# Audio tower on one core: the last product of each mixer layer in another PSUM bank, and a start with split loads, squares on VectorE and queries over two banks

## The chip, the cores and the metric

The kernel runs on one core of a Trainium2 chip. Times are microseconds of device time of one launch. A core has TensorE (PE, matmuls and transposes, writing to PSUM), VectorE (DVE), ScalarE (ACT), GpSimd (POOL) and SyncE (SP), which here only issues DMAs. PSUM has eight banks of 512 fp32 numbers per partition. The engines run their own instruction streams in order and meet through semaphores: an instruction adds to a semaphore when it is done, another waits until the semaphore has reached a count.

## The reference, cut to what matters

64 sequences of 375 frames with 128 features go through three parts: a recurrent mixer, an attention and a mixture of experts.

```python
# mixer: 4 layers
z_list = [tanh(abs(core[0]) * X * X)]
for i in range(4):
    X = tanh(X @ W_in[i] + b_in[i])
    z_list.append(tanh((abs(core[i + 1]) * X * X) @ W_out[i] + b_out[i]))
h = mean(z_list); h = mean over pairs of frames        # 187 tokens for a sequence
# attention: 8 heads, on n = layernorm(h)
scores = n @ Q[head] @ n.T; w = softmax(scores)
h = h + (w @ n) @ V[head], heads side by side
# experts: on n = layernorm(h), the best of 8 for each token, and a shared one
h = h + w2[e] @ (silu(w1[e] @ n) * (w3[e] @ n)) + sw2 @ gelu(sw1 @ n)
```

## The kernel before, in words

The features lie on the 128 partitions, the tokens run along the free dimension. Two sequences make a pair, of 2 x 374 frames (374 used of 375) and 2 x 187 tokens; there are 32 pairs. The pair loop is a software pipeline written out by hand: in turn `it` the mixer works on pair a = it + 2, the pooling, the first layer norm and the query products on b = it + 1, scores, softmax and the weighted sums on c = it, the rest of the attention, the second layer norm and the store on d = it - 1, and the choice of experts and the sorting on e = it - 2. Each engine has its own `step` with 12 steps n = 0 to 11, and the order of the calls in it is the order of its instructions. `iterations` (lines 101 to 110) writes the turns -2 to 3 and 28 to 33 out one by one, with counts known when the kernel is built; the turns 4 to 27 are a loop on the engine, two turns in a pass, and there the counts for which an instruction waits come from a register. The text calls these listed turns and counted turns.

**The mixer.** For one pair it is 16 products on PE (`mixer`, line 1011), u = 4 i + 0 to 3 for layer i: 0 and 1 are the two sequences' inner products (with W_in), 2 and 3 the outer ones (with W_out, on the squares). ScalarE turns each into a tanh (line 615): "xl" after an inner product, "z" after an outer one. GpSimd squares xl (line 511) and adds up z (line 551). Step n of PE holds product u = 4 (n div 3) at the beginning of a step with n mod 3 = 0 and 4 (n div 3) + 1 at its end; 4 (n div 3) + 2 in the middle of the next step; 4 (n div 3) + 3 near the beginning of the third. For pairs from 2 on all sixteen write the same bank, `mix_ps`, so `mix_free` (line 289) makes product u wait until ScalarE has read product u - 1. For pairs 0 and 1 the odd products write the bank `pT0_ps`, which nothing else uses yet. In the trace `mix_ps` and `b_ps` are the two halves of side_ps; pT0_ps, pT1_ps, pv_ps and d_ps all appear as bank.

**The weighted sums.** `weighted` (line 1108) makes 32 narrow matmuls into `pv_ps` at n = 9 (group 0) and at n = 3 of the next turn (group 1). VectorE copies the result out in steps 10 and 4 (`weighted_copy`, lines 786 and 787), and those two stretches are all that pv_ps is used for in the loop.

**The queries.** For each head, `queries` (line 1044) makes a product in two parts (lines 1053 and 1054) into `b_ps`, and VectorE copies it to "wide" (line 781). One bank holds one head, so head j waits for the copy of head j - 1. Head 0 follows the transposes of the normed rows (`normed_T`, at the end of step 5) and ScalarE's copy of them (line 642).

**The layer norm of pair b.** VectorE pools pairs of frames (line 775), PE transposes (line 1032), ScalarE copies to h_raw (line 638), VectorE makes the statistics (lines 746 and 749), GpSimd the root (lines 521 and 523), VectorE the normed rows (line 892).

**The start.** SP's queue issues W_in whole (line 356), the input of pair 0 whole (line 357), then the attention's and the experts' weights; ScalarE's queue issues the core vector, W_out and the two biases, and ScalarE waits for both biases before its first tanh. GpSimd does all squares, also the square of the input (line 530).

After the pair loop come the shared expert and the routed experts in tiles of 128 tokens; the change does not touch them.

Of the kernel before, what the change touches and what calls it, by code (L numbers as in the profile page):

```python
# [37 lines left out]
ALU = mybir.AluOpType  # L38
# [15 lines left out]
LAYERS = 4  # L54
# [58 lines left out]
def tiles(eng, step, ready=None):  # L113


    for t in range(LISTED):
        step(t, t, 0)
    if ready:
        ready()
    with eng.Fori(1, TILES // LISTED - 1) as turn:  # L120
        for n in range(LISTED):
            step(turn * LISTED + n, n, turn)
    for t in range((TILES // LISTED - 1) * LISTED, TILES):
        step(t, t % LISTED, t // LISTED)

# [20 lines left out]
def tower(nc, xT, w_in, b_in, w_out, b_out, core, q_w, v_w, gate_w, w1, w3, w2, sw1, sw2, out):  # L146
    ctx = ExitStack()
    with ctx:
# [136 lines left out]
        def mix_bank(a, u):  # L285

            return pT0_ps if isinstance(a, int) and a < 2 and u % 2 else mix_ps

        def mix_free(a, u):

            return a * 16 + u - (1 if isinstance(a, int) and a < 2 and u > 0 else 0)
# [27 lines left out]
        def probs_T_bank(n):  # L319
# [8 lines left out]
            "mixer_weights", "biases", "core_loaded", "attn_weights", "expert_weights", "shared_weights",  # L328
# [26 lines left out]
        def _(sp):  # L355
            sp.dma_start(w_in_sb[:, :, :], w_in).then_inc(s["mixer_weights"], 16)
            sp.dma_start(xin[:, :, :], xT[:, 0:2 * FRAMES].rearrange("p (a n) -> p a n", a=2)).then_inc(s["xin_loaded"], 16)
# [116 lines left out]
        def _(gp):  # L474
# [38 lines left out]
            def step(it, par):  # L513
                a, b, d, e = it + 2, it + 1, it - 1, it - 2
                for n in range(STEPS):
                    i, m = divmod(n, 3)
                    if runs(a) and m == 0:
                        square(a, i, 0)
# [5 lines left out]
                    if runs(a) and m == 0:  # L524
                        square(a, i, 1)
                    if runs(a) and n == 1:
                        wait(gp, s["xin_loaded"], a * 16 + 16)
                        wait(gp, s["z0_act"], a * 2)
                        for h in range(2):
                            gp.tensor_tensor(x_sq[:, h, :], xin[:, h, :], xin[:, h, :], ALU.mult)\  # L530
                              .then_inc(s["x_squared"], 1)
# [183 lines left out]
        def _(dve):  # L715
# [52 lines left out]

            def pool(b, h):
# [8 lines left out]
            def qx_copy(b, j, p):  # L778
                wait(dve, s["qx_mm"], b * 8 + j + 1)
                src = b_ps[:, 0:COLS].rearrange("p (b n) -> p b n", b=2)  # L780
                dve.tensor_copy(qx[p][:, j // 2, :, HALF * (j % 2):HALF * (j % 2) + HALF], src).then_inc(s["qx_ok"], 1)  # L781
# [69 lines left out]
            def step(it, par):  # L851
                b, c, d, e = it + 1, it, it - 1, it - 2
                for n in range(STEPS):
                    hp, m = divmod(n, 3)
                    q, two = (d, 3) if hp == 0 else (c, hp - 1)
                    if isinstance(it, int) and (it, n) in ADDED:
# [151 lines left out]
        def _(pe):  # L1008
            pe.wait_ge(s["mixer_weights"], 16)

            def mixer(a, u):
                i, outer, h = u // 4, (u // 2) % 2, u % 2
                wait(pe, s["mix_act"], mix_free(a, u))
                if outer:
# [4 lines left out]
                else:  # L1019
                    if i == 0:  # L1020
                        wait(pe, s["xin_loaded"], a * 16 + 16)
                    w, rhs = w_in_sb, (xin if i == 0 else xl[i - 1])
# [21 lines left out]
            def queries(b, j, p):  # L1044
# [4 lines left out]
                else:  # L1049
                    wait(pe, s["qx_ok"], b * 8 + j)  # L1050
                out = b_ps[:, 0:COLS].rearrange("p (b n) -> p b n", b=2)
# [56 lines left out]
            def weighted(q, g, p):  # L1108
# [4 lines left out]
                wait(pe, s["oT_ok"], q * 2 + g)  # L1113
                for half in range(2):
# [60 lines left out]
            def step(it, par):  # L1175
                a, b, c, d, e = it + 2, it + 1, it, it - 1, it - 2
                for n in range(STEPS):
# [27 lines left out]
                    if n == 3 and runs(d):  # L1205
                        weighted(d, 1, 1 - par)
                    if n == 6 and runs(d):
                        wait(pe, s["next_ok"], d)
                        heads_T(d, 1)
                    if n >= 7 and runs(b):  # L1210
                        queries(b, n - 6 + (n > 9), 1 - par)
                    if n == 9 and runs(c):
                        weighted(c, 0, par)
                    if m < 2 and runs(a):
                        mixer(a, 4 * hp + 1 + m)
                    if n == 5 and runs(b):
                        normed_T(b)
                    if n in (6, 9) and runs(b):
                        queries(b, 0 if n == 6 else 4, 1 - par)
# [107 lines left out]
```

## Time and profile before

| | us |
|---|---|
| median of 3 runs (1582.54 to 1582.65) | 1582.59 |
| the profiled execution | 1582.0 |
| its span, first to last instruction | 1580.2 |

| engine | busy us | share of the span |
|---|---|---|
| PE | 1547.0 | 98% |
| weight loads (PEld) | 1285.6 | 81% |
| DVE | 1031.3 | 65% |
| ACT | 931.6 | 59% |
| POOL | 875.1 | 55% |

The table of slices cuts the span in 40 parts: PE is busy at 60% in the first of them and at 90% or more in all that follow but the last, which has 70%. The granted clock of PE is 0.998 of full speed over the span. The chain that ended last lies on PE for 94% of the span. A record of a matmul takes longer than the distance to the next one, since matmuls are pipelined; distances between starts say what one costs. A mixer product in fp32 is two records of each kind: two weight loads and two matmuls.

### The profile page before, as it was taken

Reading aid. Unit: us, or ns where it says so; the run is one execution under the profiler, and the core shown is the slowest. Engines: PE = TensorE matmul, PEld = TensorE weight load, DVE = VectorE, ACT = ScalarE, POOL = GpSimd, SP = SyncE. Lnnn points to the kernel's source line nnn. Section 1 sums busy time; section 2 is a strip of 40 time slices with the busy share of each in tenths; the row PEclk is TensorE's granted clock in tenths of the full one; section 3 lists DMA queues with packets and bytes.
Section 4 is the critical chain, followed back from the end, with each engine's and each line's share of the span. In section 5 each row is a group of like instructions: output and inputs, shape, how many; then the busy total and the mean of one; then the engine's idle time right before and its main releaser. Section 6 shows DMA issues by size and latency. Waiting matters only on the chain.

```text
span 1580.2 us, 39761 instructions
## 1 busy us (share of the span) xinstructions
PE 1547.0 (98%) x11469; PEld 1285.6 (81%) x11470; DVE 1031.3 (65%) x2918; ACT 931.6 (59%) x2131; POOL 875.1 (55%) x1095
## 2 busy tenths in 40 slices
PE   6999999999999999999999999999999999999997
PEld 2688777788778788778878877888778799999997
DVE  2467777777777777777777777777430137777775
ACT  4566666666666666666666666665433345555553
POOL 6556666666566666566666566662220016666665
PEclk9999999999999999999999999999999999999999
DMA  3001000001100001100001100001274323333332
GB/s 126 11 15 41 26 26 29 26 24 34 34 24 24 29 24 34 34 24 24 29 24 31 37 24 24 28 18 56 62 234 145 108 65 47 47 48 48 47 47 28
DMA packets 87842, 71.59 MB, mean 45 GB/s; under 512 B 10081, under 2 KB 79201, under 8 KB 87649
## 3 DMA queue, kind: packets, MB, share of 16 engines
q1 hardware_dynamic: 69328, 57.48, 12.5%
q0 software_dynamic: 17872, 13.01, 5.7%
q8 instruction: 36, 0.59, 0.2%
q10 hardware_dynamic: 576, 0.27, 0.1%
q14 instruction: 30, 0.24, 0.1%
HBM read 39.28 MB, written 32.10 MB: 45 GB/s over the span
## 4 chain that ended last, share of the span: by engine, by line
PE 94%; DVE 2%; POOL 1%; issue 1%; ACT 1%; DMA 0%; POOLq 0%; SPq 0%; ACTq 0%; DVEq 0%
PE side_ps L1023 21%; PE score_ps L1084 15%; PE side_ps L1053 7%; PE bank L1263 6%; PE score_ps L1263 6%; PE bank L1171 5%; PE bank L1104 5%; PE side_ps L1054 3%; PE bank L1118 3%; PE bank L1275 3%; PE side_ps L1275 3%; PE score_ps L1155 3%; PE side_ps L1155 3%; PE bank L1122 2%; PE bank L1105 2%; PE bank L1028 2%
## 5 line engine op out<-in xcount | busy, mean ns | idle before, releaser
L511 POOL TENSOR_TENSOR sq<-xl 128x374 f32<-128x374 f32 x256 | 206.4, 810 | 226.1 <-ACT xl L615 225.5
L865 DVE TENSOR_REDUCE neg_max<-score_ps 128x2 f32<-128x374 f32 x378 | 204.7, 542 | 155.9 <-PE score_ps L1084 152.2
L1084 PE MATMUL score_ps<-xnT,wide 128*128 128x187 f32 x1512 | 305.3, 324 | 0.0
L1084 PEld LDWEIGHTS score_ps<-xnT,wide 128*128 128x128 f32 x1512 | 244.3, 188 | 38.8 <-issue 0.6
L1023 PE MATMUL side_ps<-sq,w_out_c 128*128 128x374 f32 x496 | 206.0, 497 | 5.9 <-POOL sq L511 5.0
L615 ACT ACTIVATE xl<-side_ps,b_in_sb 128x374 f32<-128x374 f32 x248 | 142.1, 573 | 115.8 <-PE side_ps L1023 114.1
L551 POOL TENSOR_TENSOR z_sum<-z_sum,z 128x374 f32<-128x374 f32 x192 | 185.2, 977 | 41.6 <-ACT z L615 41.6
L781 DVE COPY wide<-side_ps 128x374 f32<-128x374 f32 x256 | 139.6, 545 | 104.6 <-PE side_ps L1054 98.5
L615 ACT ACTIVATE z<-side_ps,b_out_sb 128x374 f32<-128x374 f32 x248 | 142.5, 575 | 102.0 <-PE side_ps L1023 102.0
L587 POOL DMA_INDIRECT out_rows<-h_raw,tile_ids x76 | 118.3, 1557 | 78.9 <-DVE h_raw L997 65.4
L650 ACT ACTIVATE wide<-score_ps,neg_max 128x187 f32<-128x187 f32 x378 | 136.5, 415 | 42.1 <-DVE neg_max L865 42.1
L1053 PE MATMUL side_ps<-xnT,q_sb 128*128 128x256 f32 x512 | 156.1, 386 | 3.0 <-DVE wide L781 2.4
L1023 PE MATMUL side_ps<-xl,w_in_sb 128*128 128x374 f32 x372 | 158.0, 506 | 0.5
L563 POOL DMA_INDIRECT sorted_rows<-rows,place_i x96 | 98.6, 1027 | 94.0 <-DVE place_i L827 53.9
L650 ACT ACTIVATE prob<-score_ps,neg_max 128x187 f32<-128x187 f32 (+1 forms) x378 | 136.4, 414 | 23.6 <-DVE neg_max L865 23.3
L581 POOL CAST tile_ids<-z 128x1 int32<-128x1 f32 x101 | 76.9, 762 | 125.7 <-DMA z<-sorted_rows 101.3
L625 ACT ACTIVATE pT<-bank 128x374 f32<-128x374 f32 x128 | 62.1, 485 | 105.0 <-PE bank L1105 104.9
L1053 PEld LDWEIGHTS side_ps<-xnT,q_sb 128*128 128x128 f32 x512 | 89.6, 190 | 41.7 <-DVE wide L781 9.9
L1054 PEld LDWEIGHTS side_ps<-xnT,q_sb 128*128 128x128 f32 x512 | 96.8, 189 | 13.7
L1263 PE MATMUL bank<-xn,up_w 128*128 128x128 f32 x808 | 106.8, 275 | 0.0
L1263 PE MATMUL score_ps<-xn,up_w 128*128 128x128 f32 x808 | 106.7, 275 | 0.0
L1263 PEld LDWEIGHTS bank<-xn,up_w 128*128 128x128 f32 x808 | 98.3, 192 | 0.2 <-issue 0.2
(174 smaller groups left out, 3261.1 us busy)
## 6 DMA issues: line engine op xcount, KB each, us to landing
xin<-in_xT SPq DMA_DIRECT2D x32, 374.0 KB, 3.1
z<-sorted_rows SPq DMA_DIRECT2D x101, 66.0 KB, 1.8
xn2T_store<-xn2T SPq DMA_DIRECT2D x32, 187.0 KB, 2.9
sq<-xn2T_store SPq DMA_DIRECT2D x31, 192.0 KB, 2.5
h_store<-rows SPq DMA_DIRECT2D x32, 128.0 KB
wide<-in_w SPq DMA_DIRECT2D x16, 256.0 KB, 3.7
w_sb<-in_w SPq DMA_DIRECT2D x1, 2048.0 KB, 9.3
h_store<-rows SPq DMA_DIRECT2D x32, 59.0 KB
```

Source lines behind the costliest of these rows:

```text
L511: gp.tensor_tensor(sq[i][:, h, :], xl[i][:, h, :], xl[i][:, h, :], ALU.mult).then_inc(s["squared"], 1)
L551: gp.tensor_tensor(z_sum[:, h, :], left[:, h, :], right[:, h, :], ALU.add)\
L587: gp.indirect_dma_start(out, bass.IndirectOffsetOnAxis(ap=tile_ids[n % RES][:, :], axis=0), res[n % RES][:, :], None, bounds_check=ROWS - ...
L615: act.activation(dst[:, h, :], mix_bank(a, u)[:, 0:FRAMES], ACT.Tanh, bias=bias[:, i:i + 1])\
L650: e = act.activation(prob[hp % 2][0:score_rows(n), row, half * HALF:half * HALF + TOK], scores_in(c, n)[:, t, :], ACT.Exp, bias=neg_max[0: ...
L781: dve.tensor_copy(qx[p][:, j // 2, :, HALF * (j % 2):HALF * (j % 2) + HALF], src).then_inc(s["qx_ok"], 1)
L865: dve.tensor_reduce(neg_max[0:score_rows(n), n % 4, :], scores_in(c, n), AX.X, ALU.max, negate=True)\
L1023: pe.matmul(mix_bank(a, u)[:, 0:FRAMES], w[:, i, :], rhs[:, h, :], start=True, stop=True)\
L1053: pe.matmul(out[:, :, main:main + 128], q_sb[:, j, :], mains_of(xnT[p][:, :]), start=True, stop=True)
L1054: pe.matmul(out[:, :, tail:tail + M1], q_sb[:, j, :], tails_of(xnT[p]).rearrange("p (b n) -> p b n", b=2), start=True, stop=True)\
L1084: v = pe.matmul(out[:, t, :], q, xnT[p][:, half * HALF:half * HALF + TOK], start=True, stop=True)
L1263: m = pe.matmul(up_ps[2 * i + n % 2][:, c * 128:c * 128 + 128], up_w[n % SLOTS][:, i, c * 128:c * 128 + 128], xgT[n % 2][:, :], start=True ...
```

## The change

In the steady state (pairs 2 to 31) the products 3, 7, 11 and 15 of a pair write pv_ps in place of mix_ps. Product u with u mod 4 = 3 then waits for ScalarE's reading of the one before it in pv_ps, four products back (count u - 3), and for VectorE's copy of the weighted sums (`oT_ok`); the first product of a layer waits for product u - 2 instead of u - 1; the weighted sums wait until ScalarE has read the last product in pv_ps ahead of them (product 11 for group 0, product 3 for group 1).

At the start: W_in's first layer and the input of each sequence of pair 0 are loads of their own, and the rest of W_in comes behind them. The squares of xl of pairs 0 and 1 are made by VectorE, at the beginning of steps 0, 3, 6 and 9, ahead of what it does there. The queries of pair 0 with j = 1, 3, 5 write pT1_ps, and those up to j = 6 wait for the copy two back; the transposes of the normed rows of pair 0 move from step 5 to step 6, behind product 9, and its first query from step 6 to step 7.

```diff
+def squared_by_dve(pair):
+    return isinstance(pair, int) and 0 <= pair < 2
...
         def mix_bank(a, u):
-            return pT0_ps if isinstance(a, int) and a < 2 and u % 2 else mix_ps
+            if isinstance(a, int) and a < 2:
+                return pT0_ps if u % 2 else mix_ps
+            return pv_ps if u % 4 == 3 else mix_ps
+
+        def query_bank(b, j):
+            return pT1_ps if isinstance(b, int) and b == 0 and j in (1, 3, 5) else b_ps
 
         def mix_free(a, u):
-            return a * 16 + u - (1 if isinstance(a, int) and a < 2 and u > 0 else 0)
+            if isinstance(a, int) and a < 2:
+                return a * 16 + u - (u > 0)
+            return a * 16 + u - (3 if u % 4 == 3 else u % 4 == 0)
...
         @block.sync
-            sp.dma_start(w_in_sb[:, :, :], w_in).then_inc(s["mixer_weights"], 16)
-            sp.dma_start(xin[:, :, :], xT[:, 0:2 * FRAMES].rearrange("p (a n) -> p a n", a=2)).then_inc(s["xin_loaded"], 16)
+            sp.dma_start(w_in_sb[:, 0, :], w_in[:, 0, :]).then_inc(s["first_weights"], 16)
+            sp.dma_start(xin[:, 0, :], xT[:, 0:FRAMES]).then_inc(s["first_half"], 16)
+            sp.dma_start(xin[:, 1, :], xT[:, FRAMES:2 * FRAMES]).then_inc(s["xin_loaded"], 16)
+            sp.dma_start(w_in_sb[:, 1:LAYERS, :], w_in[:, 1:LAYERS, :]).then_inc(s["mixer_weights"], 16)
...
         @block.gpsimd   (the same condition for square(a, i, 1))
-                    if runs(a) and m == 0:
+                    if runs(a) and m == 0 and not squared_by_dve(a):
                         square(a, i, 0)
...
                         wait(gp, s["z0_act"], a * 2)
+                        if isinstance(a, int) and a == 0:
+                            gp.wait_ge(s["first_half"], 16)
...
         @block.vector
+            def square(a, i, h):
+                dve.wait_ge(s["mix_act"], a * 16 + 4 * i + h + 1)
+                dve.tensor_tensor(sq[i][:, h, :], xl[i][:, h, :], xl[i][:, h, :], ALU.mult).then_inc(s["squared"], 1)
...
             def qx_copy(b, j, p):
                 wait(dve, s["qx_mm"], b * 8 + j + 1)
-                src = b_ps[:, 0:COLS].rearrange("p (b n) -> p b n", b=2)
+                src = query_bank(b, j)[:, 0:COLS].rearrange("p (b n) -> p b n", b=2)
...
                 for n in range(STEPS):
                     hp, m = divmod(n, 3)
+                    if m == 0 and squared_by_dve(a):
+                        square(a, hp, 0)
+                        square(a, hp, 1)
...
         @block.tensor
-            pe.wait_ge(s["mixer_weights"], 16)
+            pe.wait_ge(s["first_weights"], 16)
...
             def mixer(a, u):
                 i, outer, h = u // 4, (u // 2) % 2, u % 2
                 wait(pe, s["mix_act"], mix_free(a, u))
+                if u % 4 == 3 and not (isinstance(a, int) and a < 2):
+                    wait(pe, s["oT_ok"], {3: a * 2 - 5, 7: a * 2 - 4, 11: a * 2 - 4, 15: a * 2 - 3}[u])
...
-                    if i == 0:
+                    if isinstance(a, int) and (a, u) == (0, 0):
+                        pe.wait_ge(s["first_half"], 16)
+                    elif i == 0:
                         wait(pe, s["xin_loaded"], a * 16 + 16)
+                    if isinstance(a, int) and (a, u) == (0, 4):
+                        pe.wait_ge(s["mixer_weights"], 16)
...
             def queries(b, j, p):
-                    wait(pe, s["qx_ok"], b * 8 + j)
-                out = b_ps[:, 0:COLS].rearrange("p (b n) -> p b n", b=2)
+                    wait(pe, s["qx_ok"], b * 8 + j - (1 if isinstance(b, int) and b == 0 and j < 7 else 0))
+                out = query_bank(b, j)[:, 0:COLS].rearrange("p (b n) -> p b n", b=2)
...
-            def weighted(q, g, p):
+            def weighted(q, g, p, a):
                 wait(pe, s["oT_ok"], q * 2 + g)
+                if runs(a):
+                    wait(pe, s["mix_act"], a * 16 + (12 if g == 0 else 4))
+                else:
+                    pe.wait_ge(s["mix_act"], PAIRS * 16)
...
+                    if n == 7 and isinstance(b, int) and b == 0:
+                        queries(b, 0, 1 - par)
...
-                    if n == 5 and runs(b):
+                    if runs(b) and n == (6 if isinstance(b, int) and b == 0 else 5):
                         normed_T(b)
-                    if n in (6, 9) and runs(b):
-                        queries(b, 0 if n == 6 else 4, 1 - par)
+                    if n == 6 and runs(b) and not (isinstance(b, int) and b == 0):
+                        queries(b, 0, 1 - par)
+                    if n == 9 and runs(b):
+                        queries(b, 4, 1 - par)
```

## Rows read from the trace of the kernel before

**Rows 1.** Stretches: from:to, length, then busy time (instructions) of PE, PEld, DVE, ACT, POOL.
```profile
967.82:1001.92 34.10, 34.09 (x251) 27.25 (x249) 25.14 (x77) 22.32 (x54) 21.41 (x28) 1.00 0.10 28
1001.92:1035.59 33.67, 33.65 (x251) 27.25 (x249) 25.05 (x77) 22.28 (x54) 21.49 (x28) 1.00 0.10 30
...
0.00:51.10 51.10, 34.42 (x99) 16.98 (x100) 13.28 (x44) 22.22 (x42) 33.73 (x58) 1.00 0.27 98
```

**Rows 2.** Chain of waits, a counted turn (600 to 636): start, us, what.
```profile
607.36 0.70 PE side_ps L1023 x2
...
608.73 0.90 PE side_ps L1023 x2
...
617.98 0.43 PE side_ps L1053 x2
...
622.48 0.70 PE side_ps L1053 x2
...
633.38 0.75 PE side_ps L1023 x2
```

**Rows 3.** Chain of waits, a listed turn (1001 to 1036): products 3, 7, 8.
```profile
1008.52 0.63 PE side_ps L1023 x2
...
1016.50 0.64 PE side_ps L1023 x2
...
1017.81 0.90 PE side_ps L1023 x2
```

**Rows 4.** Waits of the weight loads, 120 to 1060: us in total, times, longest.
```profile
PEld side_ps L1023 <- ACT z L615: 6.9, 28, 0.2
```

**Rows 5.** Order of time, ACT, a counted turn: start, us, line, operation, [idle before].
```profile
606.46 0.58 ACT L615 ACTIVATE z<-side_ps,b_out_sb 128x374 f32<-128x374 f32 x1
...
608.10 0.57 ACT L615 ACTIVATE z<-side_ps,b_out_sb 128x374 f32<-128x374 f32 x1 [0.68 <-PE side_ps L1023]
608.58 0.71 ACT L650 ACTIVATE prob<-score_ps,neg_max 128x187 f32<-128x187 f32 x2
```

**Rows 6.** Order of time, DVE, the same turn.
```profile
605.96 0.27 DVE L787 COPY oT<-bank 128x118 f32<-128x118 f32 x1
606.15 0.85 DVE L892 TENSOR_SCALAR xn<-h_raw,mv,rstd 128x128 f32<-128x128 f32 x3
...
619.24 2.73 DVE L907 TENSOR_SCALAR rows<-rows,mv,rstd 128x128 f32<-128x128 f32 x3
```

**Rows 7.** DMA issues, 0 to 60: times, KB each, us from issue to landing.
```profile
w_in_sb<-in_w_in SPq DMA_DIRECT2D x1, 256.0 KB, 2.8
```

**Rows 8.** Order of time, all engines, 0 to 30.
```profile
5.71 1.58 PE L1023 MATMUL side_ps<-xin,w_in_sb 128*128 128x374 f32 x2 [5.71 <-DMA xin<-in_xT]
...
7.59 0.57 ACT L615 ACTIVATE xl<-side_ps,b_in_sb 128x374 f32<-128x374 f32 x1 [1.62 <-DMA b_out_sb<-in_b_out]
...
18.73 1.58 POOL L511 TENSOR_TENSOR sq<-xl 128x374 f32<-128x374 f32 x2
...
24.69 3.78 POOL L551 TENSOR_TENSOR z_sum<-z_sum,z 128x374 f32<-128x374 f32 x4
```

**Rows 9.** Order of time, all engines, 28 to 66.
```profile
27.64 1.91 DVE L775 TENSOR_TENSOR pooled<-z_sum 128x187 f32<-128x187 f32 x2 [20.39 <-POOL z_sum L551]
...
28.42 1.80 POOL L511 TENSOR_TENSOR sq<-xl 128x374 f32<-128x374 f32 x2
...
31.07 0.49 PE L1028 MATMUL side_ps<-ident,pooled 128*128 128x128 f32 x3
...
35.59 2.02 DVE L892 TENSOR_SCALAR xn<-h_raw,mv,rstd 128x128 f32<-128x128 f32 x3 [1.36 <-POOL rstd L523]
...
36.31 0.97 POOL L551 TENSOR_TENSOR z_sum<-z 128x374 f32<-128x374 f32 x1
...
40.84 0.55 DVE L781 COPY wide<-side_ps 128x374 f32<-128x374 f32 x1 [3.22 <-PE side_ps L1054]
...
41.44 0.70 PE L1053 MATMUL side_ps<-xnT,q_sb 128*128 128x256 f32 x2 [0.64 <-DVE wide L781]
```

More of the change, by code:

```diff
@@ L327, in tower @@
         s = {n: sem(n) for n in (
-            "mixer_weights", "biases", "core_loaded", "attn_weights", "expert_weights", "shared_weights",
+            "first_weights", "first_half", "mixer_weights", "biases", "core_loaded", "attn_weights", "expert_weights", "shared_weights",
             "filled", "dummy_rows",
@@ L523, in step @@
                         gp.tensor_tensor(rstd1[:, :], ve1[:, :], minus_half[:, :], ALU.pow).then_inc(s["rstd1_ok"], 1)
-                    if runs(a) and m == 0:
+                    if runs(a) and m == 0 and not squared_by_dve(a):
                         square(a, i, 1)
@@ L851, in step @@
             def step(it, par):
-                b, c, d, e = it + 1, it, it - 1, it - 2
+                a, b, c, d, e = it + 2, it + 1, it, it - 1, it - 2
                 for n in range(STEPS):
@@ L1205, in step @@
                     if n == 3 and runs(d):
-                        weighted(d, 1, 1 - par)
+                        weighted(d, 1, 1 - par, a)
                     if n == 6 and runs(d):
@@ L1212, in step @@
                     if n == 9 and runs(c):
-                        weighted(c, 0, par)
+                        weighted(c, 0, par, a)
                     if m < 2 and runs(a):
                         mixer(a, 4 * hp + 1 + m)
-                    if n == 5 and runs(b):
+                    if runs(b) and n == (6 if isinstance(b, int) and b == 0 else 5):
                         normed_T(b)
-                    if n in (6, 9) and runs(b):
-                        queries(b, 0 if n == 6 else 4, 1 - par)
+                    if n == 6 and runs(b) and not (isinstance(b, int) and b == 0):
+                        queries(b, 0, 1 - par)
+                    if n == 9 and runs(b):
+                        queries(b, 4, 1 - par)
                     if m == 2 and runs(c):
```

## The prediction

> **What bounds the kernel now.** I read the time by stretches first, then the chain of waits inside one turn, then the start. By stretches [rows 1] one full turn of the pair loop takes 34.10 us and TensorE (PE) is busy for 34.09 of it: in the loop nothing but PE sets the time, and only what shortens PE's own sequence can help. The first 51.10 us are the opposite, PE busy for 34.42, and there chains of other engines decide. A busy PE is not a PE at its best, so the second view is the chain of waits through one turn. A mixer product is two records and costs 0.63 to 0.64 us when its weights were loaded behind the matmul before it, as in [rows 3]. In the counted loop three of a pair's sixteen products cost more [rows 2]: product 7 (607.36) 0.70, product 8 (608.73) 0.90, product 3 (633.38) 0.75. That is why the waits of the weight loads [rows 4] put 28 waits of 0.25 us (6.9 in all) on the tanh "z", one for every turn of that window. The reason is the single bank: product 8 writes the bank from which ScalarE still reads product 7 (its tanh runs from 608.10 to 608.67 [rows 5]), and the weight load is then exposed as well. In the turns written out one by one [rows 3] the same product pays the same 0.90, while products 3 and 7 pay nothing; that turn takes 33.67 [rows 1].
>
> **Main part: products 3, 7, 11 and 15 to the bank of the weighted sums (pv).** What goes: product 8 no longer needs product 7's tanh, only product 6's, which ended at 607.04 [rows 5]. It saves its late start and the exposed load: 0.90 - 0.63 = 0.27. Product 3 saves 0.75 - 0.64 = 0.11, product 7 0.70 - 0.64 = 0.06. Product 11 could save a hundredth or two, but that is lost again: behind it the query product at 622.48 starts late and costs 0.70 against the 0.43 at 617.98, because VectorE copies the query before it only after three writes of 2.73 us at 619.24 [rows 6], the end of a chain ScalarE, GpSimd, VectorE that begins at product 9. That chain keeps its length from product 9, so what PE gains between 9 and 622.48 becomes waiting. What PE gains before product 9 moves the chain with it. So a counted turn gains 0.11 + 0.06 + 0.27 = 0.44, and with the few hundredths by which later records follow more closely I take 0.47. There are 24 counted turns with a mixer pair (pairs 6 to 29): 24 x 0.47 = 11.3 us. The six listed pairs 2 to 5, 30 and 31 gain product 8 alone: 6 x 0.28 = 1.7. Together 13.0.
>
> What is late next: product 9 shares its bank with product 8 as before. Product 8's tanh comes as much earlier as product 8 ends, about 0.33 (at 609.3), and ScalarE is free for it at 609.2, behind the exponentials that begin at 608.58 and take 0.71 [rows 5], a few hundredths earlier with product 7. So product 9 meets that tanh just as it does now; the cover here is under 0.1 us.
>
> The added waits. Products 3, 7, 11, 15 wait for VectorE's copy out of pv. For product 7 that copy ends at 606.23 [rows 6], 1.1 ahead of product 7's place in the chain at 607.36 [rows 2] and, since a weight load goes some tenths ahead, about 0.6 before that. Queued behind product 7 on PE are the transposes of the normed rows, so a late copy would hold the layer norm chain. The weighted sums wait for the tanh of product 3 or of product 11; products 4 and 12, which stand ahead of them on PE, wait for the same two tanh today, so these waits are met before PE comes to them. For products 3, 11 and 15 the copy lies further back than for product 7, or (15) is made behind the query copy that PE itself feeds. I cost all six added waits at nothing; the bounds are zero and, if each broke the pull-ahead of the weights as the tanh wait breaks it at product 8, 0.27 each.
>
> The Trainium skill, Perfetto Trace Analysis, "Identifying Dependency Chains", says that an instruction that waits on several engines may get separate semaphore instructions put ahead of it. No row of the page shows those instructions. By that rule product 7, which would then wait on three engines, could lose its pull-ahead; the sum by it is the slower rival below.
>
> **The start.** First loads: PE's first product at 5.71 waits for the whole input and could start near 3.7 (my estimate: the queue's first load, 256 KB, lands 2.8 us after its issue [rows 7], which comes within the first microsecond, and some 250 KB of the new order suffice). But ScalarE's first tanh at 7.59 is released by the load of the biases [rows 8], which does not move, so of the 2 us only the second product counts: the second tanh comes about 0.5 earlier. First squares: GpSimd takes about 0.8 each (1.58 for two at 18.73 [rows 8]); VectorE copies the same 374 columns in 0.55, its sum of 187 pairs takes 0.96 (1.91 for two at 27.64 [rows 9]). I take 0.55, bounds 0.55 and 1.5 (0.96 after a blocked half microsecond). Each of pair 0's four layers has the first square in its chain (0.26 less) and the second behind it; from layer 2 GpSimd's running sums delay the squares too (those at 18.73 follow such a sum). I take 0.3, 0.3, 0.8 and 0.6: 2.0. Pair 1's first squares wait at 28.42 behind four sums of 3.78 us [rows 8, 9]; freed of the squares these sums end some 2.5 earlier (two squares of 0.8 gone from their front, and the 1 us that pair 0 has gained), and VectorE squares without them, but it does so before it pools: the pooled transposes at 31.07 come at about 28.3, 2.8 earlier in all. From there the layer norm chain keeps its length: VectorE's three writes of 2.02 at 35.59 stay [rows 9], and the squares of the second layer now stand ahead of its statistics, which GpSimd's free time pays back. First queries: each second one no longer waits for VectorE's copy (0.64 idle at 41.44, and so again at 48.01, each with its weight load exposed [rows 9]); of the stretch up to pair 2's first product at 51.10 two such waits go, 2 x (0.64 + 0.1), 1.5 us. One new stall appears: query 5 waits for copy 3, which VectorE makes only after pair 1's squares of layer 3, and that takes a part back. Net 1.2. Sum of the start: 2.8 + 1.2 = 4.0, bounds 1.5 (squares blocked, queries as before) and 6.
>
> The skill's SBUF - State Buffer, "Who interferes with whom", speaks against these squares: a VectorE instruction with two SBUF inputs contends with a GpSimd instruction that reads SBUF, and the later one waits for it in full. The trace shows such a pairing: the three normed writes take 2.02 us at 35.59, with a GpSimd sum of 0.97 among them at 36.31, and 0.85 at 606.15 [rows 6, 9]. By the rule some of the sixteen squares lose up to a sum of about 0.95 us each (3.78 for four [rows 8]); with four of them on the chain the start would give about 2 instead of 4.
>
> **The sum.** 11.3 + 1.7 + 4.0 = 17.0 us. The profiled execution took 1582.0 (span 1580.2 and 1.8 around it), so 1565.0; the median of the runs, 1582.59, is 0.6 above it, so 1565.6. The turns without a mixer and the experts behind the loop run the same instructions and only move.
>
> **Rivals.**
> 1. The wait moves from product 8 to product 9. ScalarE has the exponentials of step 5 between the tanh of 7 and of 8; if VectorE's maximum before them is not earlier, product 8's tanh stays at its time and product 9 waits. For: cover under 0.1 us. Against: both tanh and maximum follow PE by the same amounts. Then only products 3 and 7 gain: 24 x 0.19 = 4.6, plus 4.0: 1574.0.
> 2. Nothing comes of the loop, because other chains of that length lie under PE's; only the start gains: 1578.6. Against it stands the listed turn, 33.67 against 34.10 with the same work [rows 1].
> 3. More: the counted turn falls to the listed turn's 33.67 and loses product 8's 0.28 too, 0.71 a turn: 24 x 0.71 = 17.0, with 1.7 and 4.0 it is 22.7, 1559.9. For it: 0.43 between the turns is more than products 3, 7 and 11 explain (0.19 at most). Against: those other hundredths come from waits that stay.
> 4. Slower: the six added waits a turn. PE takes them in order; each that has to read a counted value just ahead of a weight load exposes the load, as product 8's wait does: 6 x 0.27 = 1.62 a turn, 24 x 1.62 = 38.9: 1604. It decides from 17.0 / 24 = 0.71 a turn, that is with three of the six. Against: some ninety counted waits a turn cost at most 0.43 together, by the listed turn, under 0.005 each.
> 5. Slower in the bank: the copy out of pv at 606.23 moves over product 7's start; it needs 1 us of delay, and then each us costs 24. Its price is held in case 4.
>
> **How the numbers follow.** Forecast 0.58 (with the bounds of the start and 0.35 to 0.55 a turn 1561 to 1571), rival 1 0.14, rival 2 0.09, rival 3 0.10, slower (4 and 5) 0.07 and a rest of 0.02 near zero. Time: that of the forecast. The range takes rival 3 and rival 1 with their spread and leaves out rival 2's upper half and the slower case: 1559 to 1577. A measurement of this kernel can tell about 0.2%, 3.2 us, from no change. Forecast, rivals 1 and 3 and about half of rival 2 (4.0 against 3.2) lie beyond it: faster 0.86; same, with the other half and the rest, 0.07; slower 0.07.
>
> **What would show it.** In the chain of the changed kernel product 8 costs 0.63 to 0.64 and starts straight after the transposes, products 3 and 7 too; the weight loads no longer wait for "z"; the counted turn takes about 33.6; the query at 622.48 still waits, a little longer. The first query product of pair 0 stands near 37 and the first of pair 2's mixer near 47. Wrong it would be if product 9 shows the wait, if the weighted sums or product 7 wait for a tanh or a copy, or if squares on VectorE take a microsecond and more.

## The result and the profile after

The changed kernel takes 1562.67 us (median of 3 runs, 1562.39 to 1564.56) against 1582.59: ratio 0.9877, 95% interval 0.9855 to 0.99, 19.9 us less where 17.0 were forecast. The profiled execution took 1562.39, its span 1560.6, that is 19.6 less than the span of before.

Where they come from is read by the same stretches as [rows 1]: the start up to pair 2's first product, a counted turn, the listed turn of pair 30 (from:to, length, then busy time of PE, PEld, DVE, ACT, POOL, PE's granted clock, share and GB/s of the DMA engines).

```profile
0.00:46.45 46.45, 32.88 (x99) 16.56 (x100) 21.79 (x59) 21.95 (x42) 22.43 (x42) 1.00 0.30 107
580.11:613.72 33.61, 33.59 (x251) 27.25 (x249) 25.19 (x77) 22.37 (x54) 21.41 (x28) 1.00 0.10 29
982.93:1016.33 33.40, 33.40 (x250) 27.25 (x249) 25.05 (x77) 22.27 (x54) 21.52 (x28) 1.00 0.10 30
```

The start is 4.65 shorter (51.10 to 46.45). The counted turns are two to a pass and alternate a little, so all 24 are taken together: from pair 6's first product to pair 30's it was 818.78 (183.14 to 1001.92) and is 805.66 (177.27 to 982.93), 13.1 less, 0.547 a turn (34.116 to 33.569). Pairs 2 to 5 give 1.22, pair 30 0.27, all behind that 0.34. Sum 19.6.

Inside a counted turn, the chain of waits (start, us, what). The lines are products 3, 7, 8, 9 and 11, then the wait ahead of query 5, and query 5.

```profile
586.71 0.63 PE bank L1054 x2
...
594.70 0.63 PE bank L1054 x2
...
595.98 0.64 PE side_ps L1054 x2
...
597.58 0.63 PE side_ps L1054 x2
...
602.07 0.63 PE bank L1054 x2
...
609.44 0.70 PE side_ps L1084 x2
```

Against [rows 2], product 3 fell from 0.75 to 0.63, product 7 from 0.70 to 0.63 and product 8 from 0.90 to 0.64; product 9, which shares its bank with product 8 as before, has no wait. Query 5 still pays 0.70. The weight loads no longer wait for "z" anywhere between 116 and 1040 us; of the 28 waits of [rows 4] none is left. The one release by another engine in that list now is the copy ahead of query 5, nearly as before (5.9 us in 25 times there; us in total, times, longest):

```profile
PEld side_ps L1084 <- DVE wide L803: 5.6, 25, 0.4
```

The start in order of time, all engines (start, us, line, operation, count, idle time before and what ended it):

```profile
4.79 1.59 PE L1054 MATMUL side_ps<-xin,w_in_sb 128*128 128x374 f32 x2 [4.79 <-DMA xin<-in_xT]
...
6.59 0.57 ACT L632 ACTIVATE xl<-side_ps,b_in_sb 128x374 f32<-128x374 f32 x1 [1.40 <-DMA b_out_sb<-in_b_out]
...
10.58 0.93 PE L1054 MATMUL side_ps<-xl,w_in_sb 128*128 128x374 f32 x2
...
11.55 0.57 ACT L632 ACTIVATE xl<-side_ps,b_in_sb 128x374 f32<-128x374 f32 x1 [0.15 <-PE side_ps L1054]
...
12.15 0.55 DVE L789 TENSOR_TENSOR sq<-xl 128x374 f32<-128x374 f32 x1 [3.27 <-ACT xl L632]
...
15.92 1.38 DVE L789 TENSOR_TENSOR sq<-xl 128x374 f32<-128x374 f32 x2 [2.38 <-ACT xl L632]
...
18.42 6.36 POOL L568 TENSOR_TENSOR z_sum<-z_sum,z 128x374 f32<-128x374 f32 x6 [2.10 <-ACT z L632]
...
27.87 0.49 PE L1059 MATMUL side_ps<-ident,pooled 128*128 128x128 f32 x3
...
35.56 0.55 PE L1059 MATMUL side_ps<-ident,xn 128*128 128x128 f32 x3 [1.96 <-DVE xn L917]
...
36.68 0.70 PE L1084 MATMUL side_ps<-xnT,q_sb 128*128 128x256 f32 x2 [0.57 <-ACT xnT L659]
...
43.79 0.70 PE L1084 MATMUL bank<-xnT,q_sb 128*128 128x256 f32 x2 [1.06 <-DVE wide L803]
```

The first tanh is 1.0 earlier than in [rows 8] (6.59 against 7.59), still released by the bias load; the pooled transposes 3.2 earlier than in [rows 9] (27.87 against 31.07). The first query stood at 39.89 before and stands at 36.68.

One thing more changed that the kernel's text doesn't show. PE's first products have records of 1.45 to 1.59 us, later ones of 0.79 to 0.93. The short ones begin at 10.58 here and began only at 15.00 before, so product 4 of pair 0 and the tanh on it stood 1.49 apart in the kernel before (next rows) and stand 0.97 apart now.

```profile
11.90 1.45 PE L1023 MATMUL side_ps<-xl,w_in_sb 128*128 128x374 f32 x2
...
13.39 0.57 ACT L615 ACTIVATE xl<-side_ps,b_in_sb 128x374 f32<-128x374 f32 x1 [0.67 <-PE side_ps L1023]
```

### The profile page after: what moved, and what is told of

Same layout as the page of the kernel before. It is cut to its first block, busy times and chain, and to the rows that moved or that the text cites. A ratio compares the mean times of both kernels' runs of the same rounds, so it can differ in the third digit from the quotient of the medians.

```text
span 1560.6 us, 39837 instructions
## 1 busy us (share of the span) xinstructions
PE 1530.7 (98%) x11469; PEld 1285.1 (82%) x11470; DVE 1039.5 (67%) x2934; ACT 931.9 (60%) x2131; POOL 864.2 (55%) x1079
## 4 chain that ended last, share of the span: by engine, by line
PE 93%; DVE 2%; issue 2%; POOL 1%; ACT 1%; DMA 0%; POOLq 0%; ACTq 0%; DVEq 0%
PE side_ps L1054 15%; PE score_ps L1115 15%; PE side_ps L1084 7%; PE bank L1302 6%; PE score_ps L1302 6%; PE bank L1206 5%; PE bank L1054 5%; PE bank L1135 5%; PE side_ps L1085 3%; PE bank L1153 3%; PE bank L1314 3%; PE side_ps L1314 3%; PE score_ps L1190 3%; PE side_ps L1190 3%; PE bank L1157 2%; PE bank L1136 2%
## 5 line engine op out<-in xcount | busy, mean ns | idle before, releaser
L526 POOL TENSOR_TENSOR sq<-xl 128x374 f32<-128x374 f32 x240 | 193.3, 809 | 203.6 <-ACT xl L632 203.0
L1054 PE MATMUL side_ps<-xl,w_in_sb 128*128 128x374 f32 x372 | 154.8, 498 | 0.1
L1054 PE MATMUL side_ps<-sq,w_out_c 128*128 128x374 f32 x256 | 105.7, 495 | 3.9 <-DVE sq L789 2.4
L632 ACT ACTIVATE z<-bank,b_out_sb 128x374 f32<-128x374 f32 x128 | 73.3, 572 | 59.0 <-PE bank L1054 59.0
L1054 PE MATMUL bank<-sq,w_out_c 128*128 128x374 f32 x256 | 102.2, 481 | 0.6 <-DVE sq L789 0.6
```

Of the source, the lines that this page charges most:

```text
L526: gp.tensor_tensor(sq[i][:, h, :], xl[i][:, h, :], xl[i][:, h, :], ALU.mult).then_inc(s["squared"], 1)
L632: act.activation(dst[:, h, :], mix_bank(a, u)[:, 0:FRAMES], ACT.Tanh, bias=bias[:, i:i + 1])\
L1054: pe.matmul(mix_bank(a, u)[:, 0:FRAMES], w[:, i, :], rhs[:, h, :], start=True, stop=True)\
```

## The experiments

Theory: in the loop, what goes is the wait of a product for the tanh of the product just before it in the same bank, 13 us in all; the start gives 4; the six added waits cost nothing. Rivals: the added waits cost something that the bank's gain hides; one product (product 8) makes all of it; the start's gain belongs to one of its three pieces.

**The two halves, and the waits without the bank.** `bank_only` leaves the start as before:

```diff
-            return pT0_ps if isinstance(a, int) and a < 2 and u % 2 else mix_ps
+            if isinstance(a, int) and a < 2:
+                return pT0_ps if u % 2 else mix_ps
+            return pv_ps if u % 4 == 3 else mix_ps
```

with `mix_free` and the six waits as in the change. 

> The kernel before with the bank of products 3, 7, 11 and 15 alone; its start is that of before. The theory: three single-bank waits a counted turn, of products 3, 7 and 8, go, 0.47 as forecast, 0.55 as the changed kernel's turns show (34.12 to 33.57): 24 turns and the listed ones give 13.0 to 14.9, so about 1568 to 1570. Rival: part of the loop's gain comes from the start having moved the engines against each other; then it gives clearly less than 13, 1572 or more.

Measured 1568.21 (1567.49 to 1569.66; before 1582.16 beside it), ratio 0.9913, 0.9899 to 0.9926: 14.0 less. The counted turn that was read for the full change is as long here:

```profile
585.90:619.51 33.61, 33.59 (x251) 27.25 (x249) 25.21 (x77) 22.33 (x55) 21.40 (x28) 1.00 0.10 29
```

`start_only` is the change with `mix_bank`, `mix_free` and the six waits put back. 

> The kernel before with the start alone (split loads, squares of pairs 0 and 1 on VectorE, first queries over two banks); products 3, 7, 11, 15 stay in the one bank. The theory: pair 2 begins 4.65 us earlier, as in the changed kernel, nothing is given back later, 1578.0; a counted turn stays at 34.1. Rival: the two parts share a gain, and the start alone gives 2 us or less, because the loop behind it takes back what engines other than PE had ahead.

Measured 1577.47 (1576.25 to 1579.95), ratio 0.9972, 0.9962 to 0.9981: 4.7 less. 14.0 and 4.7 make 18.7; the full change took 19.9 and, in a second series below, 18.3. So the halves add up within what the start spreads by. Over all 24 counted turns, by one profile each, it is 818.78 before, 806.61 in `bank_only`, 817.36 in `start_only` and 805.66 in the change: 12.2 of the loop's 13.1 come with the bank, and about 1 comes with the start.

`waits_only` has the six added waits, but all products of pairs 2 to 31 stay in one bank (the two waits ahead of the weighted sums, not shown, are those of the change):

```diff
                 wait(pe, s["mix_act"], mix_free(a, u))
+                if u % 4 == 3 and not (isinstance(a, int) and a < 2):
+                    wait(pe, s["oT_ok"], {3: a * 2 - 5, 7: a * 2 - 4, 11: a * 2 - 4, 15: a * 2 - 3}[u])
```

> The kernel before with the six waits a turn that the change adds, and nothing else: products 3, 7, 11 and 15 wait for VectorE's copy out of the bank of the weighted sums and the weighted sums for a mixer tanh, while all products stay in their bank. The theory: the waits are met before PE comes to them, 1582.6 within 0.5. The slower rival of the prediction: each exposes a weight load, up to 38.9 us more; half a hundredth for each wait, the bound from the listed turn, would be 0.7.

Measured 1587.25 (1585.94 to 1588.17), ratio 1.0031, 1.0019 to 1.0043: 5.1 more, so the theory of waits at no cost failed here. In the chain of waits of its counted turn products 3, 7 and 8 are

```profile
603.14 0.84 PE side_ps L1046 x2
...
611.34 0.80 PE side_ps L1046 x2
...
612.80 0.90 PE side_ps L1046 x2
```

Products 3 and 7 cost 0.09 and 0.10 more than in [rows 2], product 8 the same; the counted turns take 34.29 on average for 34.12, 4.1 us over the 24 (818.78 to 822.89), and the listed turn of pair 30 keeps its length (33.66). The rest lies in the start, where PE's clock fell (below): pair 2's first product stands at 52.90 for 51.10 in the profiled execution, which took 1587.89. Products 3 and 7 are those that in a counted turn come while their bank is still being read. The next kernel tests that reading.

`waits_first` is `waits_only` with the two waits in the other order, the copy's ahead of the tanh's:

```diff
-                wait(pe, s["mix_act"], mix_free(a, u))
                 if u % 4 == 3 and not (isinstance(a, int) and a < 2):
                     wait(pe, s["oT_ok"], {3: a * 2 - 5, 7: a * 2 - 4, 11: a * 2 - 4, 15: a * 2 - 3}[u])
+                wait(pe, s["mix_act"], mix_free(a, u))
```

> The kernel before with the six added waits and all products in one bank (measured 1587.3, +0.10 at products 3 and 7 in a counted turn), but with products 3, 7, 11 and 15 waiting for the copy first and for the tanh last. Theory A (a counted wait costs PE about a tenth of a microsecond when it stands behind one that PE really had to wait for, and nothing when it is met ahead of that): products 3 and 7 go back to a loss of 0.27 and 0.24 against a free product, the counted turn to 34.1 and the time to 1582 to 1583.5. Theory B (each added counted wait costs its tenth wherever it stands): 1587, as measured with the other order.

Measured 1581.91 (1581.41 to 1582.61), ratio 0.9998, 0.9989 to 1.0007: all of it is gone.

```profile
600.07 0.74 PE side_ps L1046 x2
...
606.47 0.73 PE side_ps L1046 x2
...
608.17 0.70 PE side_ps L1046 x2
...
609.53 0.90 PE side_ps L1046 x2
```

Product 3 (600.07, 0.74 for 0.75), product 7 (608.17) and product 8 are as in [rows 2] again (606.47 is product 6, which costs 0.73 before and after too), and the turn takes 34.09. The same six waits cost 4.1 us over the counted turns in one order and nothing in the other: in these products a wait on a count that is long reached delays PE by a tenth if it stands behind one that PE really waited for, and by nothing if it was passed before. In the changed kernel products 3 and 7 wait for a tanh four products back and cost 0.63, so nothing of that shows; the changed kernel with its waits in the other order was not run. The Trainium skill, Perfetto Trace Analysis, "Identifying Dependency Chains", says that separate semaphore instructions may be put ahead of an instruction that waits for several engines; the 0.10 fits that, though no row shows such an instruction.

**Product 7 alone in pv.** `seven_only`, start as before, with the waits that belong to product 7 and its bank:

```diff
-            return pv_ps if u % 4 == 3 else mix_ps
+            return pv_ps if u == 7 else mix_ps
```

> The kernel before with product 7 alone in the bank of the weighted sums. The theory of the single bank: product 8 (0.27) and product 7 (0.08) lose their waits, products 3 and 11 keep theirs, 24 x 0.35 and 6 x 0.27, 10 us, 1572.6. Rival: the gain comes from spreading all the products evenly, or it is that the wait of product 8 moves on to product 9 as long as 11 and 15 share the bank; then it gives 4 us or less, 1578 or more.

Measured 1572.62 (1572.56 to 1573.76), ratio 0.9942, 0.9929 to 0.9956: 9.5 of the bank's 14.0 us. So product 7's place in pv, which frees products 7 and 8, makes two thirds of it and not all. The chain shows the rest standing: product 3 (first line), product 6, then products 7 and 8 free.

```profile
594.70 0.74 PE side_ps L1046 x2
...
601.10 0.73 PE side_ps L1046 x2
...
602.80 0.63 PE bank L1046 x2
...
604.08 0.64 PE side_ps L1046 x2
```

**The three pieces of the start, each put back alone in the changed kernel.** `no_loads`:

```diff
-            sp.dma_start(w_in_sb[:, 0, :], w_in[:, 0, :]).then_inc(s["first_weights"], 16)
-            sp.dma_start(xin[:, 0, :], xT[:, 0:FRAMES]).then_inc(s["first_half"], 16)
...
+            sp.dma_start(w_in_sb[:, :, :], w_in).then_inc(s["mixer_weights"], 16)
+            sp.dma_start(xin[:, :, :], xT[:, 0:2 * FRAMES].rearrange("p (a n) -> p a n", a=2)).then_inc(s["xin_loaded"], 16)
```

> The changed kernel with the first loads whole, as before. Theory A, of the prediction: the first tanh waits for the biases at 7.59 whatever PE does, so splitting the loads is worth half a us: 1563.2. Theory B, from the changed kernel's trace: there the biases release the tanh at 6.59, because the split loads put the 512 KB of the query weights a microsecond later into the queue, and TensorE's products fall from 1.25 us to half of that 3.5 us sooner; then the undoing costs 1 to 2 us, 1563.7 to 1564.7.

`no_squares`:

```diff
-    return isinstance(pair, int) and 0 <= pair < 2
+    return False
```

> The changed kernel with the squares of pairs 0 and 1 on GpSimd again. Theory: they carry most of the start, 2 us of pair 0's layers and 0.8 of pair 1's: 1565.5. Rival (the skill's shared port: a VectorE square waits for a GpSimd sum): the squares bring 1 us or less, 1563.7 or below, since the changed trace has squares of 0.7 to 0.9 where sums run beside them.

`no_queries` puts the queries of pair 0 in one bank again and their transposes back to the end of step 5:

```diff
-            return pT1_ps if isinstance(b, int) and b == 0 and j in (1, 3, 5) else b_ps
+            return b_ps
...
-                    if runs(b) and n == (6 if isinstance(b, int) and b == 0 else 5):
+                    if runs(b) and n == 5:
```

> The changed kernel with pair 0's queries in one bank and its normed transposes in step 5. Theory: two waits of 0.74 and the wait of products 8 and 9 behind the transposes come back, less the new 1.06 stall at the sixth query: 1.2 us, 1563.9. Rival: the layer norm chain alone sets pair 0's time and the queries were hidden, no more than 0.3, 1563.0.

Measured: 1567.54 (1563.88 to 1567.81), 1566.13 (1564.25 to 1568.17) and 1571.29 (1569.42 to 1572.87; before 1582.23 beside all three). Against the 1562.67 to 1564.06 of the whole change the medians are 3.5 to 4.9, 2.1 to 3.5 and 7.2 to 8.6 longer. That is more than either theory had for the loads and for the queries, and together far more than the 4.7 of `start_only`.

But these medians hold more than the pieces. Each of the three profiled starts has a stretch with PE's granted clock at half (0.50 from 38 to 44 us in `no_loads`, from 36 to 38 in `no_squares`, from 34 to 38 in `no_queries`), that of the change has none, and the runs of these kernels spread with the clock. `no_loads` took 1563.88 in its run with a mean granted clock of 0.998, and 1567.36 to 1567.81 in the three with 0.995 or 0.996; `no_squares` took 1564.25 at 0.998 and 1568.17 at 0.995. The change took 1562.39 and 1562.67 at 0.998. At that clock the loads and the squares are worth 1.2 to 1.9 each, from one run each; `no_queries` has no run above 0.995. So what each piece is worth, and whether the pieces are independent, isn't shown.

`no_queries` is slower even than `bank_only` (1568.21). Its rows show a wait beside the clock:

```profile
34.93 0.90 PE L1059 MATMUL side_ps<-ident,xn 128*128 128x128 f32 x3 [3.52 <-DVE xn L917]
...
35.63 1.46 PE L1054 MATMUL side_ps<-xl,w_in_sb 128*128 128x374 f32 x2
...
47.63 0.70 PE L1084 MATMUL side_ps<-xnT,q_sb 128*128 128x256 f32 x2 [2.32 <-DVE wide L803]
```

With the transposes in step 5 PE stands 3.52 us at their head, with pair 1's two inner products (35.63) queued behind; in the change these are made at 31.88 and 32.70, and the wait is 1.96. Pair 1's products being late, VectorE's squares on them are, and behind those the copy for which a query waits (2.32 against 1.06). By these rows the move of three transposes by one step weighs more than the second bank, but no kernel here separates the two. Besides, PE runs at half clock in two stretches of that start (0.57 on average from 32 to 40 us), which belongs to what comes next.

**PE's clock in the start.** The granted clock reads 1.00 all through the start of the profiled executions of before and after (also over the first products with their long records, which the column thus doesn't tell apart). In ten of the other twelve profiled executions it falls back for a stretch to 0.50, the lower of its two levels (1.2 GHz); the two without such a stretch are those with the filler matmuls below. Three kernels ask whether that spreads the times. `after_again` is the changed kernel once more.

> The changed kernel once more, as the yardstick for the kernels beside it. Theory A (the pieces of the start are worth 3 to 4 us together and spread with a spell of PE's clock): 1561 to 1566, and in the rows of its start either no stretch below a granted clock of 1.0 (then pair 2's first product near 46.5) or one (then near 48 to 50). Theory B (the start is always the same and the differences between earlier runs are the chip): the median lies within 0.5 us of 1562.7 and pair 2's first product at 46.4.

Measured 1564.06 (1563.29 to 1567.16; before 1582.32 beside it), ratio 0.989, 0.9875 to 0.9905. `after_warm` adds matmuls that nothing reads, where PE idles:

```diff
+            def filler(count):
+                for _ in range(count):
+                    pe.matmul(d_ps[:, 0:384].rearrange("p (a n) -> p a n", a=3), ident[:, :],
+                              w_in_sb[:, 0:3, :], start=True, stop=True)
...
             def normed_T(b):
+                if isinstance(b, int) and b == 0:
+                    filler(3)
...
             def queries(b, j, p):
+                if isinstance(b, int) and b == 0 and j == 5:
+                    filler(2)
```

> The changed kernel with five matmuls more in pair 0's start, each of 128x384 from constant tiles into a bank that nothing reads there: three ahead of the transposes of the normed rows (where PE idles 1.96 us) and two ahead of query 5 (1.06 us idle). Theory A (the granted clock falls after stretches in which PE had little to do): no stretch of the start past 15 us shows a granted clock below 1.0, pair 2's first product stands at 46 to 47, the runs lie close together, and the median is 1 to 2 us below that of the unfilled kernel beside it. Theory B (the falls have nothing to do with PE's own work): falls appear as before and the five matmuls cost up to 5 x 0.64 less the idle time, 0.2 to 1 us more.

Measured 1562.6 (1561.31 to 1563.41), ratio 0.9873, 0.9858 to 0.9888. By stretches (columns as above; PE's clock is the first number behind the engines), first `after_again`, then `after_warm`:

```profile
21.00:25.00 4.00, 2.96 (x7) 1.44 (x6) 0.62 (x1) 1.20 (x3) 4.00 (x5) 0.78 0.00 0
25.00:29.00 4.00, 3.75 (x6) 1.39 (x6) 1.78 (x4) 1.66 (x3) 0.85 (x2) 0.50 0.35 96
```

```profile
21.00:25.00 4.00, 2.23 (x7) 0.70 (x5) 1.74 (x2) 2.11 (x4) 4.00 (x5) 1.00 0.00 0
25.00:29.00 4.00, 2.98 (x8) 1.31 (x9) 2.25 (x4) 1.72 (x3) 2.75 (x3) 1.00 0.09 11
```

The fall in `after_again` lies ahead of the first filler, and in the same stretch `after_warm` had no fall although PE did less there. The 1.5 us between the medians thus can't be put down to the filler. Nor are the falls all that spreads the start: pair 2's first product stands at 47.59 in `after_warm`, which has no fall, and at 46.45 in the changed kernel; the short records begin at 12.48 in the one and at 10.58 in the other. That a fall costs its time is plain (the records of a product last 1.45 in it at 36.87 in `no_queries`, 0.80 outside); what decides whether one comes stays open.

**A version that beats both.** What is left in the loop is query 5, behind VectorE's three writes [rows 6]. `rows_split` makes two of them where they were and the third after the next query copy:

```diff
+                    if n == 10 and runs(d):
+                        normed_row(RT - 1, par)
                     if n >= 6 and runs(b):
                         qx_copy(b, n - 6 + (n > 9), 1 - par)
...
-                        for t in range(RT):
...
+                        for t in range(RT - 1):
+                            normed_row(t, par)
```

> The changed kernel with one thing more: VectorE writes the last of the three normed rows of pair d one step later, so that the copy of query 4 comes ahead of it. The theory of the chain from product 9 to the sixth query: the weight load of that query waits 0.25 for VectorE and costs 0.70 instead of 0.43 in every turn; the copy would come 0.2 to 0.3 earlier, a turn loses 0.15 to 0.27, 28 turns 4 to 7.5 us: 1555 to 1559. Rival: the copy is bound by PE's own query before it, or the last row, written beside a GpSimd sum, makes the transposes late; then 1562.7 or more.

Measured 1557.38 (1556.74 to 1560.28), ratio 0.9843, 0.9829 to 0.9856. Order of time on VectorE, the changed kernel:

```profile
606.21 2.72 DVE L932 TENSOR_SCALAR rows<-rows,mv,rstd 128x128 f32<-128x128 f32 x3
608.85 0.54 DVE L803 COPY wide<-side_ps 128x374 f32<-128x374 f32 x1
```

and `rows_split`:

```profile
606.66 1.95 DVE L875 TENSOR_SCALAR rows<-rows,mv,rstd 128x128 f32<-128x128 f32 x2
608.94 0.55 DVE L803 COPY wide<-side_ps 128x374 f32<-128x374 f32 x1 [0.33 <-PE side_ps L1091]
...
610.04 1.04 DVE L875 TENSOR_SCALAR rows<-rows,mv,rstd 128x128 f32<-128x128 f32 x1
```

In the first the copy begins as the writes end; in the second VectorE has been idle for 0.33 and takes the query as soon as PE is through. Query 5 then costs what the others do, and the turn 33.34:

```profile
609.86 0.44 PE side_ps L1090 x2
```

```profile
576.67:610.01 33.34, 33.34 (x250) 27.24 (x249) 25.41 (x77) 22.30 (x54) 21.34 (x27) 1.00 0.10 29
```

0.24 a turn, 24 x 0.24 = 5.8 us. Its profiled execution, the slowest of the five with 1560.28, had two falls of the clock in its start. `split_warm` is this version with the five filler matmuls.

> The same five matmuls in the version that writes the last of the three normed rows of pair d one step later, ahead of the copy of query 5 (measured 1557.4, with two stretches of half clock in its start, from 36.7 to 40.1 and 46.9 to 50.4). Theory A: both stretches go, about 1.7 us each, and pair 2's first product comes near 46.5 to 47: 1554 to 1556. Theory B: 1557 to 1558.

Measured 1556.17 (1555.66 to 1556.4), ratio 0.9834, 0.982 to 0.9847. First `rows_split`, then `split_warm`:

```profile
37.00:41.00 4.00, 4.00 (x13) 2.95 (x12) 1.41 (x3) 0.78 (x2) 0.13 (x1) 0.61 0.00 0
45.00:49.00 4.00, 3.10 (x9) 2.05 (x10) 1.85 (x4) 0.98 (x2) 0.49 (x1) 0.74 0.00 0
```

```profile
37.00:41.00 4.00, 4.00 (x21) 3.06 (x20) 2.13 (x4) 2.23 (x5) 1.57 (x2) 1.00 0.02 4
45.00:49.00 4.00, 4.00 (x20) 3.11 (x19) 1.78 (x4) 2.67 (x6) 2.72 (x3) 1.00 0.01 2
```

Both falls are absent and pair 2's first product stands at 46.30 for 50.13; its five runs lie within 0.8 us, those of `rows_split` within 3.5. The medians differ by 1.2 and the intervals overlap: that the filler steadies the start is likely, that it is faster isn't shown.

## Why the prediction was right, point by point

- **What bounds it.** Right: nothing but PE's own sequence counted in the loop, and the counted turn stayed PE-bound (33.59 busy of 33.61).
- **Products 3, 7, 8.** Right in place and nearly in size: 0.12, 0.07 and 0.26 off, where 0.11, 0.06 and 0.27 were worked out; `seven_only` shows that the two products that product 7's bank touches carry 9.5 us by themselves. The turn was under-sized: 0.47 taken, 0.547 measured, 13.1 instead of 11.3 us. Part of what was missing are products 0 and 11, which cost 0.03 less each, and about 1 us of the 13.1 comes with the start (`bank_only` has 12.2). Rival 3's 0.71 wasn't reached: the counted turn stays at 33.57, the listed one of pair 30 is at 33.40. The Trainium skill, Perfetto Trace Analysis, "Matmuls", asks that independent products rotate through PSUM banks, so that one's evacuation overlaps the next one's matmuls; product 8's 0.90 and 0.64 agree.
- **Query 5.** The step "what PE gains between 9 and 622.48 becomes waiting" failed, by some hundredths: from product 9 to query 5 it was 11.90 (610.58 to 622.48) and is 11.86 (597.58 to 609.44). The wait did not grow. The forecast took it as a thing that stays; `rows_split` got 0.24 a turn from it.
- **Listed pairs.** 1.7 forecast, 1.22 for pairs 2 to 5 and 0.27 for pair 30, with pair 31 in the 0.34 behind it: right.
- **Product 9.** Right: no wait moved to it, and rival 1 is out. ScalarE takes product 8 as soon as PE has it, and is done 0.35 ahead of product 9 (ScalarE in order of time):

```profile
596.65 0.58 ACT L632 ACTIVATE xl<-side_ps,b_in_sb 128x374 f32<-128x374 f32 x1
```

- **The added waits.** Costed at nothing, and nothing they cost. Both sides of rival 4 were wrong in size: where the waits did cost (`waits_only`), the price was 0.10 and neither 0.27 nor under 0.005, and two of the six paid it, 4.1 us over the counted turns and not 38.9.
- **The start.** 4.0 forecast, 4.65 found: 3.21 up to the first query, 1.44 from there to pair 2's first product, where 2.8 and 1.2 were taken. The step that the load of the biases "does not move" failed. It stays on ScalarE's queue, but lands earlier. PE's first product came at 4.79, where 3.7 was the estimate. Issue, KB, us to landing, before, then after, then `no_loads`, where the loads alone are whole again:

```profile
b_out_sb<-in_b_out ACTq DMA_DIRECT2D x1, 2.0 KB, 5.3
```

```profile
b_out_sb<-in_b_out ACTq DMA_DIRECT2D x1, 2.0 KB, 4.3
```

```profile
b_out_sb<-in_b_out ACTq DMA_DIRECT2D x1, 2.0 KB, 5.4
```

The new order on SP's queue thus moves a load on ScalarE's. It cuts two loads into four and so issues the 512 KB of the query weights 0.94 later (2.65 for 1.71); which of the two does it, no run separates. The first tanh is at 6.59, with whole loads at 7.72.

So the sum of the start is right in part by luck. Of the 3.20 up to the pooled transposes 1.00 comes with the first tanh, which the forecast held fixed. From the first tanh on it is 23.48 before and 21.28 after (7.59 to 31.07, 6.59 to 27.87), 2.20 where 2.8 was taken, and 0.5 of that is product 4's, whose records had become short by then and not yet in the kernel before. So the squares brought at most 1.7 of the 2.8.

The squares were sized by the copy, 0.55, and that is what a square takes alone (12.15); those beside GpSimd's sums take 0.7 to 0.9 on average (1.38 for two at 15.92), and the longest of the sixteen 1.19. That one passes the microsecond which the prediction named as a sign of being wrong; the others are below it on average. The Trainium skill's SBUF - State Buffer, "Who interferes with whom", is borne out in kind, but no square lost a whole sum of 0.95, and the start did not fall to the 2 us that the rule would have given. The pairing that the prediction read from [rows 9] is of another kind: the three normed writes read one tensor each, a square two.
- **Where the sum was short.** 17.0 against 19.6 in the span: 1.8 in the counted turns, 0.65 in the start, 0.34 behind the loop, less 0.2 in the listed pairs.

## What to carry to other kernels

When an engine is 100% busy, look for the instructions that cost more than their twins in the chain of waits: freeing products 7 and 8 (0.70 and 0.90 beside 0.64) was worth 9.5 us, the whole start 4.7. Put the wait that is met last at the end of an instruction's list of waits; the order alone was worth 4.1 us in the loop of `waits_only`. And in an in-order queue ask what stands behind a wait: three transposes one step too early held PE for 3.52 us in place of 1.96, with two products behind them. Compare times of a start only with its profile beside them: here the runs of one kernel lie up to 3.9 us apart (`no_loads`, `after_again`).

## What the runs showed of the hardware

A wait on a count already reached costs PE 0.10 us behind a wait that was not met, and nothing ahead of it (product 7 0.80 and 0.70, product 3 0.84 and 0.74, in `waits_only` and `waits_first`).

The granted clock of PE fell back to its lower level in the start of some executions and not in others of the same kernel: of two profiles of the changed kernel one shows it (0.50 from 25 to 29 us), with PE as busy before it in both (3.17 of the 4 us from 17 to 21). Pair 2's first product stands at 48.10 in that one and at 46.45 in the other, so a piece of the start that is worth less than 2 us needs the profile beside its times.

A load of 2 KB on ScalarE's queue took 4.3 us to land in place of 5.3 when the two loads at the head of SP's queue were cut into four, which puts the 512 KB behind them 0.94 us later.
